# A recommendation tower on one core: table loads held back at the start, the last Gram's copies divided, and layer 2 of tile 2 split around it

**Profiler page.** One profiled execution on the slowest core, in us unless ns is written; L12 is line 12 of the kernel. 1 busy time (PEld: TensorE's weight loads), 2 busy tenths in 40 slices (PEclk: granted clock), 3 DMA queues, 4 the chain that ended last, 5 costly groups with the idle time before them and its releaser, 6 DMA issues.

```text
span 112.1 us, 2666 instructions
## 1 busy us (share of the span) xinstructions
PE 104.6 (93%) x1096; PEld 94.1 (84%) x1096; DVE 70.4 (63%) x142; ACT 63.5 (57%) x128; POOL 67.0 (60%) x68
## 2 busy tenths in 40 slices
PE   6997899999999999998999999699999979969992
PEld 6983788888888888998999999598997979959980
DVE  5399999999999999910098046921793142078120
ACT  4259497996997990983096255711784112077111
POOL 0787777777788777877777777777777600000000
PEclk9999999999999999999999999999999999999999
DMA  2998999988769912121221122112211200000000
GB/s 40 345 257 316 335 390 382 331 319 299 214 185 392 392 64 53 50 50 47 64 59 47 53 57 64 48 47 60 63 47 47 61 15 0 6 0 0 0 0 1
DMA packets 5661, 14.57 MB, mean 130 GB/s; under 512 B 1681, under 2 KB 1937, under 8 KB 5522
## 3 DMA queue, kind: packets, MB, share of 16 engines
q1 hardware_dynamic: 3314, 10.06, 25.0%
q0 software_dynamic: 2048, 4.20, 13.5%
q10 hardware_dynamic: 288, 0.15, 0.7%
HBM read 14.41 MB, written 0.00 MB: 129 GB/s over the span
## 4 chain that ended last, share of the span: by engine, by line
POOL 45%; PE 31%; issue 14%; DMA 5%; ACT 2%; DVE 1%
POOL rows L260 45%; PE mlp L358 10%; PE gram L332 7%; PE mlp L369 6%; DMA rows<-in_cold,ids 4%; PE mlp L338 3%; PE turned L269 2%; PE turned L316 2%; DMA ids<-in_ids 2%; PE mlp L377 2%; ACT pairs L210 1%; DVE embed L201 1%; ACT distance L613 0%; ACT h L609 0%
## 5 line engine op out<-in xcount | busy, mean ns | idle before, releaser
L260 POOL DMA_INDIRECT rows<-in_cold,ids x64 | 66.8, 1044 | 21.7 <-issue 19.2
L298 PE MATMUL gram<-onehot,hi 128*128 128x512 f32 (+1 forms) x96 | 35.5, 378 | 1.0 <-ACT onehot L587 1.0
L298 PE MATMUL gram<-onehot,lo 128*128 128x512 f32 (+1 forms) x96 | 34.6, 368 | 0.0
L210 DVE COPY pairs<-gram 30x128 f32<-30x128 f32 (+4 forms) x64 | 18.1, 283 | 21.9 <-PE gram L332 16.4
L466 DVE TENSOR_SCALAR onehot<-hot_ids,consts 128x1024 fp32r<-128x1024 int16 (+1 forms) x45 | 29.9, 720 | 1.9 <-DMA hot_ids<-in_hot_ids 1.9
L210 ACT COPY pairs<-gram 30x128 f32<-30x128 f32 (+4 forms) x64 | 16.5, 258 | 14.8 <-PE gram L332 10.4
L298 PEld LDWEIGHTS gram<-onehot,hi 128*128 128x128 f32 x96 | 18.1, 188 | 5.0 <-ACT onehot L587 1.9
L298 PEld LDWEIGHTS gram<-onehot,lo 128*128 128x128 f32 x96 | 18.1, 189 | 2.8
L550 ACT CAST hi<-raw 128x1024 fp32r<-128x1024 f32 (+2 forms) x12 | 12.5, 1047 | 7.1 <-DMA raw<-in_hot 4.9
L332 PE MATMUL gram<-embed 128*64 128x60 f32 x512 | 15.8, 222 | 0.3 <-ACT embed L566 0.3
L332 PEld LDWEIGHTS gram<-embed 128*64 128x64 f32 x512 | 15.3, 138 | 1.0 <-issue 0.7
(11 more groups left out here) (29 smaller groups left out, 73.9 us busy)
## 6 DMA issues: line engine op xcount, KB each, us to landing
raw<-in_hot SPq DMA_DIRECT2D x6, 512.0 KB, 5.4
raw<-in_hot SPq DMA_DIRECT2D x4, 640.0 KB, 4.6
hot_ids<-in_hot_ids SPq DMA_DIRECT2D x5, 256.0 KB, 6.5
rows<-in_cold,ids POOLq DMA_INDIRECT x64, 3.0
w_pairs<-in_w_pairs SPq DMA_DIRECT2D x1, 1024.0 KB, 7.1
raw<-in_hot SPq DMA_DIRECT2D x2, 256.0 KB, 3.9
w_bot<-in_w_bot SPq DMA_DIRECT2D x1, 512.0 KB, 6.8
w<-in_w SPq DMA_DIRECT2D x1, 512.0 KB, 8.0
```

Of the source, the lines that this page charges most:

```text
L210: last = copy(pairs[lane * QUAD:lane * QUAD + n, t % 2, :, q * QUAD:(q + 1) * QUAD], own[:, q % 2 * S + col:q % 2 * S + col + JB, :])
L260: pool.indirect_dma_start(out=rows[:, t % 2, c, :], out_offset=None, in_=cold_in[c], in_offset=bass.IndirectOffsetOnAxis(ap=ids[:, t * len ...
L298: last = pe.matmul(found[:, f, :], part[:, c % HILO, at:at + D], onehot[:, (KT_AT[h] + kt) % ONE, f, s0:s1], start=(kt == 0 and part is hi ...
```

**Timings so far.**

| what | value |
|---|---|
| median of 3 runs | 113.76 us (113.14 to 114.66) |
| profiled execution: time | 114.12 us |
| profiled execution: span | 112.1 us |
| TensorE (PE) busy | 104.6 us, 93% |
| VectorE (DVE) busy | 70.4 us, 63% |
| ScalarE (ACT) busy | 63.5 us, 57% |
| GpSimd (POOL) busy | 67.0 us, 60% |
| chain that ended last, by engine | POOL 45%, PE 31%, issue 14%, DMA 5% |
| granted TensorE clock, mean | 0.998 |

**Computes.**

```python
e = jnp.stack([tbl_0[ids[:, 0]], ..., tbl_26[ids[:, 26]]], axis=1)      # 512 x 27 x 128
interactions = jnp.einsum('bfd,bgd->bfg', e, e).reshape(B, F * F)
z = jnp.concatenate([bottom, interactions[:, TRIL_IDX]], axis=1)          # 128 + 351
h = jnp.concatenate([z, bottom], axis=1)                                  # 607
h = jnp.maximum(h @ W_top1 + b_top1, 0.0)                                 # 512
h = jnp.maximum(h @ W_top2 + b_top2, 0.0)                                 # 256
y = h @ W_top3                                                            # 1
```

**Modification.** The queue of SyncE waits for the first chunk of the first hot table and for that table's ids before it issues the third chunk and what follows. TensorE's order is moved at several places. The copies of tile 3's first pass are made in two halves of the Gram's columns, the first half as soon as half of the Gram's matmuls are done. `y_ps` of tile 3 lies in another PSUM bank, layer 3 of the last tile waits for its two inputs one at a time, and the zero multiplications are fewer.

```diff
-        y_ps = mlp[0:1, 1, 3 * P:4 * P]
+        def y_ps(t):
+            return mlp[0:1, int(t < TILES - 1), 3 * P:4 * P]
...
-        def copy_pairs(copy, t, quarters, over, lanes):
+        def copy_pairs(copy, t, quarters, over, lanes, first=0, end=QUAD):
...
-                    last = copy(pairs[lane * QUAD:lane * QUAD + n, t % 2, :, q * QUAD:(q + 1) * QUAD],
-                                own[:, q % 2 * S + col:q % 2 * S + col + JB, :])
+                    last = copy(pairs[lane * QUAD:lane * QUAD + n, t % 2, :, q * QUAD + first:q * QUAD + end],
+                                own[:, q % 2 * S + col:q % 2 * S + col + JB, first:end])
...
             load_chunk(0)
             load_chunk(1)
+            sp.wait_ge(hot_ids_loaded[0], 16)
+            sp.wait_ge(raw_loaded[0], 16)
             load_chunk(2)
             load_hot_ids(1)
...
+                    if t == TILES - 1 and g == QUAD // 2 - 1:
+                        last.then_inc(half_gram_ready, 1)
                 last.then_inc(gram_ready, 1)
...
             def layer3(t):
                 pe.wait_ge(h2_by_dve, t + 1)
-                pe.wait_ge(h2_by_act, t + 1)
+                if t < TILES - 1:
+                    pe.wait_ge(h2_by_act, t + 1)
                 for k in range(M2):
+                    if t == TILES - 1 and k == 1:
+                        pe.wait_ge(h2_by_act, t + 1)
...
-            warm(14, gram[:, 3 * B:3 * B + P])
+            warm(10, gram[:, 3 * B:3 * B + P])
...
             layer1(0)
-            turn(11)
             pe.wait_ge(w2_loaded, 16)
             layer2(0)
+            turn(11)
+            layer3(0)
             grams(2)
-            layer3(0)
             layer1(1)
             turn(12)
             layer2(1)
             turn(13)
             layer3(1)
-            layer1(2)
+            layer1(2, (0, 1))
             turn(14)
+            layer1(2, (2, 3))
+            layer2(2, (0,))
             turn(15)
-            layer2(2)
             grams(3)
+            layer2(2, (1,))
             layer3(2)
-            pe.wait_ge(h2_by_dve, 3)
             pe.wait_ge(y_ready, 3)
             for m in range(M1):
                 layer1_bottom(3, m)
-            warm(10, turned[0][:, 0, :])
+            warm(6, turned[0][:, 0, :])
             layer1(3)
...
+            def take_half_over(t, half):        # VectorE
+                dve.wait_ge(gram_ready if half else half_gram_ready, t + 1 if half else 1)
+                last = copy_pairs(dve.tensor_copy, t, range(2), True, range(NQ), half * QUAD // 2, (half + 1) * QUAD // 2)
+                if half:
+                    last.then_inc(over_by_dve, 2)
...
             relu1(2, 0)
+            take_quad(14)
             relu1(2, 2)
-            take_quad(14)
             take_quad(15)
+            dve.wait_ge(h1_summed, 2 * M1)
+            take_half_over(3, 0)
+            take_half_over(3, 1)
             relu2(2)
-            take_over(3, (0, 1))
-            take_over(3, (2, 3))
             take_under(3, (0, 1))
...
             relu1(0, 3)                          # ScalarE
+            relu2(0)
             take_quad(11)
-            relu2(0)
+            take_y(0)
             take_over(2, (0, 1))
-            take_y(0)
             take_over(2, (2, 3))
...
             take_quad(15)
+            act.wait_ge(h1_summed, 2 * M1)
+            take_half_over(3, 0)
+            take_half_over(3, 1)
             relu2(2)
-            take_over(3, (0, 1))
+            take_under(3, (0, 1))
             take_y(2)
-            take_over(3, (2, 3))
-            take_under(3, (0, 1))
             take_under(3, (2, 3))
```

More of the change, by code:

```diff
@@ L154, in build_dlrm @@
         gram_ready = sem("gram_ready")
+        half_gram_ready = sem("half_gram_ready")
         over_by_dve = sem("over_by_dve")
@@ L339, in layer1_bottom, with layer1 @@
                           start=(m < 2), stop=False, skip_group_check=True)
-            def layer1(t):
-                for m in range(M1):
+            def layer1(t, ms=range(M1)):
+                for m in ms:
                     if m == 0:
@@ L360, in layer1, with layer2 @@
                     last.then_inc(h1_summed, 1)
-            def layer2(t):
-                for m in range(M2):
+            def layer2(t, ms=range(M2)):
+                for m in ms:
                     for k in range(M1):
@@ L374, in layer3 @@
                 pe.wait_ge(h2_by_dve, t + 1)
-                pe.wait_ge(h2_by_act, t + 1)
+                if t < TILES - 1:
+                    pe.wait_ge(h2_by_act, t + 1)
                 for k in range(M2):
-                    last = pe.matmul(y_ps, w3[:, k:k + 1], h2[:, k, :], start=(k == 0), stop=(k == M2 - 1))
+                    if t == TILES - 1 and k == 1:
+                        pe.wait_ge(h2_by_act, t + 1)
+                    last = pe.matmul(y_ps(t), w3[:, k:k + 1], h2[:, k, :], start=(k == 0), stop=(k == M2 - 1))
                 last.then_inc(y_summed, 1)
             pe.wait_ge(cold_set, 1)
-            warm(14, gram[:, 3 * B:3 * B + P])
+            warm(10, gram[:, 3 * B:3 * B + P])
             look_up(0)
@@ L601, in take_under, with take_half_over @@
                     last.then_inc(pairs_by_act, 1)
+            def take_half_over(t, half):
+                act.wait_ge(gram_ready if half else half_gram_ready, t + 1 if half else 1)
+                last = copy_pairs(act.copy, t, range(2, 4), True, range(NQ), half * QUAD // 2, (half + 1) * QUAD // 2)
+                if half:
+                    last.then_inc(over_by_act, 2)
             def relu1(t, m):
@@ L612, in take_y @@
                 act.wait_ge(y_summed, t + 1)
-                act.copy(y[0:1, t * P:(t + 1) * P], y_ps).then_inc(y_ready, 1)
+                act.copy(y[0:1, t * P:(t + 1) * P], y_ps(t)).then_inc(y_ready, 1)
             n = len(HOT[0][0])
```

**Outcome.** Run time went up by 3.0%.

The change made the kernel slower. The changed kernel took 116.70 us (median of 4 runs, 116.33 to 117.51) and the kernel before, beside it, 114.11 us (4 runs), 2.59 us less: a ratio of 1.0298, with a 95% interval of 1.0252 to 1.0343. The profiled execution took 116.33 us with a span of 114.5 us, where the span before was 112.1.

A forecast was written before the change was run, and what follows sets the result against it. The prediction took TensorE's program order to set the end from 72 us on, with under 1 us to spare against the gathers before. Terms +0.5 - 0.5 - 1.1 + 1.1 - 0.25 gave about -0.3 us: 113.4 us, range 112.2 to 114.5.

The forecast's parts named there:

- the middle: From the second Gram to the last: 0.5 us gained around the third Gram, 1.1 us by an earlier last Gram.
- the rest of the tail: Behind the last Gram: the late copy of the tile-2 result delays layer 1 of tile 3, giving 1.1 us back.
- The start loses 0.5 us: Start: the third chunk is issued later, after a landing, and TensorE's early look-ups hang on it; 0.5 us lost.
- Around the third Gram 0.5 us are gained: Third Gram: layer 2 of tile 0 runs while the last row is in flight, layer 3 hides behind quad 11's copy.
- the last Gram begins 1.1 us earlier: End: half of layer 2 of tile 2 moves behind the Gram and a wait between the last turns is filled.
- VectorE needs some 4.5 us behind the last Gram: Behind the last Gram: VectorE needs some 4.5 us, not 4.76, since half-size copies cost well over half.
- layer 1 of tile 3 starts 6 us behind its end: Tail: result copied some 3.5 us behind the Gram, bottom and zero products follow; layer 1 starts at 6 us, not 4.9.
- Layer 3 divided saves 0.25 us: Last tile: dividing layer 3 saves 0.25 us at the last wait.

**Why the prediction was wrong.**

The forecast was 113.4 us, slightly faster; measured were 116.70 us, 2.59 us above the 114.11 of the kernel before beside it (ratio on record 1.0298).

**The main cause is the pair of waits at the start, and by the recorded ratios more than half of what they cost comes by way of TensorE's clock.** Added alone to the kernel before they cost 3.1% (116.52 us; by the median of the spans 2.5 us); taken out of the changed kernel they leave 113.76 us, the median of the kernel before. They cost in two ways. The third table chunk is issued behind the landing of the first and rounded 1.47 us later (9.01 us, 7.54 before), which makes TensorE's look-ups 1.45 us late. And TensorE's granted clock falls to half for a stretch more often. How often, by executions with a mean clock of 0.985 or less:

| kernel | chip | median, us | ratio | clock fell in |
|---|---|---|---|---|
| before, beside the others | first, second | 113.76, 113.59 | | 3 of 19, 0 of 7 |
| changed | not on record | 116.70 | 1.030 | 4 of 4 |
| changed, waits out | first | 113.76 | 1.003 | 5 of 10 |
| changed, layer 2 of tile 2 put back | first | 114.19 | 1.009 | 4 of 10 |
| changed, zero products behind the last Gram | first | 115.38 | 1.016 | 2 of 4 |
| before, with the waits alone | first | 116.52 | 1.031 | 4 of 4 |
| the same, early idle time filled | second | 114.50 | 1.010 | 0 of 4 |
| changed, both idle times filled | second | 114.81 | 1.012 | 0 of 4 |

With the waits and an unfilled start the clock fell in 14 of 22 executions, without the waits in 8 of 36, with the start filled by zero products in none of 8. By the ratios with and without filling the clock is some three fifths of the loss in the changed kernel ((1.0298 - 1.0123) / 0.0298) and two thirds with the waits alone (by the medians of the spans 1.45 of 2.5 us); the ratios' intervals leave the first share anywhere from a quarter to nine tenths. The late load is the rest, in the changed kernel together with the late copy of tile 2's result and less what the new order gains. The waits are not the only part that the loss needs: with them in place and layer 2 of tile 2 put back ahead of the last Gram the kernel took 114.19 us, a ratio of 1.009, so that the order of the tail carries a part too.

The Trainium skill, "TensorE: Matmul & The Clock Gate", Part 1, says of this clock that "the default state is throttled, and activity releases the throttle". The runs agree in the main: 0.50 in the stretch behind the idle time with the waits alone, 1.00 in the same stretch with the idle time filled. They do not say when an idle time brings a fall: behind the last Gram TensorE was busy for 1.94 of 3.5 us in the changed kernel and for 1.95 of 3.5 with the waits taken out, and only the first was followed by a granted 0.50.

Added up, the forecast had -0.25 us and the two recorded spans differ by 2.40. Of the 2.65 us between them 1.59 are the clock behind the last Gram, which was in no term, and 0.88 the start (1.38 for 0.5); the middle gained 0.40 less than the 1.6 forecast, the rest of the tail cost 1.04 for 1.1, and the end gained 0.16 more (0.41 for 0.25).

Point by point:

- *The start loses 0.5 us.* The sign was right, the size was not, the second mis-sized term: the third chunk came 1.47 us later, the second Gram 1.38 us. The first chunk had been said to come earlier; it did not (5.07 us, 5.16 before, and 4.70 with the waits taken out). The forecast saw that TensorE hangs on the third chunk by way of ScalarE, and then did not add up what a load that is issued anew behind a landing takes: its issue ended at 5.58 us (1.20 + 4.38), 2.99 later than before, and it was rounded from 9.01, 3.43 us behind its issue (4.95 before). The Trainium skill, "DMA: Bandwidth & Descriptors", Issuing engines are not separate DMA queues, says that DMAs started by the scalar, sync or gpsimd engine all run on the same 16 DMA engines and interleave with each other. One might conclude that holding some back helps the others; here the first chunk was no sooner for it.
- *TensorE's clock.* This is the step that failed. The sum priced every product at full clock, without a reason, though idle times of TensorE lay ahead, early and behind the last Gram. In the profiled execution the fall came behind the Gram: the eight bottom products took 2.08 us at a granted 0.50, 1.13 before, and the six zero products 2.22, where 1.50 was measured at full clock. The stretch from the last Gram to layer 1 took 11.45 us, and 9.86 with the idle time filled. These 1.59 us were in no term. With the waits alone the fall came early instead, from 12.6 to about 16 us, and the second Gram was 2.58 us late.
- *Around the third Gram 0.5 us are gained, and the last Gram begins 1.1 us earlier.* Of these 1.6 us together 1.20 were measured, from the second Gram to the last one. The second term held (1.09 us from layer 1 of tile 1 to the last Gram, 14.83 us and 15.92 before); the first gave 0.11 us (from the second Gram to layer 1 of tile 1 16.91 us, 17.02 before), because layer 2, now ahead of the turn, waits 0.63 us for a ReLU, and the third Gram for the copy of the last turned quad. Behind a late start even this is worth less: the kernel before, with the waits and its clock kept up, takes 32.17 us for the same stretch, since its wait for the gather goes, so that the new order brings 0.43 us there.
- *VectorE needs some 4.5 us behind the last Gram, and layer 1 of tile 3 starts 6 us behind its end, for 4.9.* VectorE's copies ended 4.56 us behind it (103.31 - 98.75). The 6 us are right but for the clock: 104.74 - 98.83 = 5.9 us with the idle times filled, 106.25 - 98.75 = 7.5 in the changed kernel. With layer 2 of tile 2 put back ahead of the Gram and the copy of its result between the half copies, the stretch from the Gram to layer 1 fell to 8.79 us (8.82 before).
- *Layer 3 divided saves 0.25 us.* Measured were 0.31 us from layer 2 of the last tile to the store (3.16 us, 3.47 before), and 0.41 from its layer 1.

Left open: in which place the clock fell in the three executions of the changed kernel whose timeline was not read; why without the waits it still fell in 5 of 10 executions, more often than before (the fewer zero products at the start and the idle time behind the last Gram both stayed in that kernel), in one of them with a span of only 111.6 us; and how far the second chip, on which both kernels with a filled start ran and no unfilled kernel with the waits did, has a part in their clock of 1.00. At a clock of 1.00 the two chips agree: the changed kernel with the tail filled had spans of 112.6 and 113.0 us on the first chip at a clock of 1.00, and with both idle times filled 112.8 to 113.1 on the second; the changed kernel itself had 114.5 to 115.7.

**What to carry to other kernels.**

Holding back later loads so that the first lands sooner pays only if the first does land sooner; look for what the next consumer waits for (here the third chunk, in ScalarE's program order ahead of the one-hots), and add a whole issue-to-landing time to it. When a change makes TensorE wait, price the products behind the wait at half clock too, as a case of its own, and compare the clocks of several executions and not of one. An idle time that can't be avoided can be filled with products of zeros, if they end before what is waited for arrives.

**What the runs showed that was not expected.**

The granted clock does not show every slow stretch. In the changed kernel the first look-ups, from 6.87 us to about 10 us, took 0.63 us each and followed each other at 0.43 us, against 0.39 and 0.23 us in the kernel before, while the granted clock of these stretches reads 1.00. The same 0.63 us at 0.43 is what such products took with the waits alone where the record does read 0.50 (13.7 to 15.4 us). Without the start waits the same is seen from 6.25 to 9.83 us. It belongs to the execution and not to the program alone: with layer 2 of tile 2 put back, and with TensorE kept busy behind the last Gram alone, the start is programmed alike and took 0.39 us at 0.23, and in these two executions the granted clock fell later, between 12 and 17 us, which it did not in the two with the slow first look-ups. In the changed kernel it cost nothing, since TensorE had to wait for ScalarE's one-hots behind them until 12.99 us; without the start waits TensorE had no idle time behind them up to 18 us, so there it may have cost time. The counts of falls above go by the granted clock and do not hold such stretches. Durations have to be read beside the clock.

That a copy of half the size costs well over half was forecast; the sizes are 216 ns on VectorE for 30 x 64 elements against 282 ns for 30 x 128, and 204 against 258 ns on ScalarE.
